# Two blocks of TensorE's turn swapped in the hybrid passes of a graph network kernel

### What is the reference?

```python
for l in range(W1.shape[0]):
    h = _leaky(x @ W1[l] + b1[l]) @ W2[l] + b2[l]
    e = _leaky(edge_attr @ We1[l] + be1[l]) @ We2[l] + be2[l]
    msg = h[src] * e * dot_scale[l]
    agg = jax.ops.segment_sum(msg, dst, num_segments=n)
    out = x + agg * res_w[l]
    ...
```

### Which lines change?

TensorE's turn calls `add_up` of unit n ahead of `edge_features` of unit n+2. The instructions, their waits and their buffers stay what they are; the same functions run in another order on TensorE's queue.

```diff
                         expand(w_later)
                     if w_ahead and w_ahead.near:
                         hidden_layer(w_ahead)
+                    if w:
+                        add_up(w)
                     if w_later and w_later.near:
                         edge_features(w_later)
-                    if w:
-                        add_up(w)
 
                 pe.sem_inc(s_added, AHEAD)
                 for pos in range(-4, 0):
```

### What does the profiler show before the change?

The page is one execution under the profiler, slowest core; times in us unless marked ns, Lnnn a source line. Parts: engine busy times, 40 slices in busy tenths (PEclk is TensorE's granted clock), DMA queues, the critical chain, the costliest instruction groups (busy, mean ns, idle before and its releaser), DMA issues. The chain is left out here.

```text
span 15357.1 us, 413725 instructions
## 1 busy us (share of the span) xinstructions
PE 11318.4 (74%) x130288; PEld 10331.1 (67%) x130582; DVE 9695.1 (63%) x18669; ACT 7111.4 (46%) x13428; POOL 9229.6 (60%) x9383
## 2 busy tenths in 40 slices
PE   0488887699465878787777777767776777777585
PEld 0366765588455878787677677767776776677485
DVE  8788887577897232323566766676666667666624
ACT  0244442122365555554455455545554555555454
POOL 0377777677585757575455565555565555655474
PEclk9899998555567999999999899989998999999798
DMA  3244443222376656565444344434443443444464
GB/s 111 65 125 125 125 126 93 58 80 80 109 245 216 199 168 199 168 199 161 113 132 131 104 131 131 135 100 132 132 130 103 131 132 102 136 133 135 118 199 121
DMA packets 1358517, 2047.09 MB, mean 133 GB/s; under 512 B 548358, under 2 KB 769158, under 8 KB 1357062
## 3 DMA queue, kind: packets, MB, share of 16 engines
q1 hardware_dynamic: 1009441, 1568.71, 33.0%
q0 software_dynamic: 276480, 306.10, 9.8%
q10 hardware_dynamic: 71280, 155.74, 2.7%
HBM read 1600.25 MB, written 429.35 MB: 132 GB/s over the span
## 5 line engine op out<-in xcount | busy, mean ns | idle before, releaser
L1222 POOL DMA_INDIRECT rows_buf<-feature_table,idx_buf x3680 | 3775.3, 1026 | 2563.5 <-issue 1401.1
L897 POOL DMA_INDIRECT rows_buf<-feature_parts,idx_buf x2176 | 2057.1, 945 | 966.1 <-issue 383.7
L936 ACT ACTIVATE sums_space<-banks 128x384 bf16<-128x384 f32 x3920 | 1661.5, 450 | 1267.1 <-PE banks L953 1228.6
L1355 PE MATMUL banks<-sums_space,tmp 128*128 128x192 bf16 x14210 | 1445.7, 257 | 927.6 <-DVE sums_space L1447 922.6
L953 PE MATMUL banks<-table_parts,tmp 128*128 128x192 bf16 x13720 | 1783.3, 247 | 378.9 <-DMA tmp<-one_hots 378.6
L1355 PEld LDWEIGHTS banks<-sums_space,tmp 128*128 128x128 fp8e4 x14210 | 1277.3, 135 | 1131.0 <-issue 1125.1
L751 POOL DMA_INDIRECT rows_buf<-attention_table,idx_buf x1664 | 1621.7, 975 | 508.9 <-issue 499.4
L966 PE MATMUL banks<-sums_space,tmp 128*128 128x192 bf16 x13720 | 1779.5, 247 | 0.0
L1284 ACT ACTIVATE sums_space<-onehot 128x448 bf16<-128x448 f32 (+1 forms) x1475 | 875.5, 594 | 1923.8 <-DVE onehot L1442 1914.5
L1342 PE MATMUL banks<-table_parts,tmp 128*128 128x64 bf16 x42630 | 1529.0, 198 | 127.3 <-issue 125.7
L1342 PEld LDWEIGHTS banks<-table_parts,tmp 128*128 128x128 fp8e4 x42630 | 1485.3, 102 | 142.9 <-issue 141.0
(11 more groups left out here) (406 smaller groups left out, 21921.0 us busy)
## 6 DMA issues: line engine op xcount, KB each, us to landing
tmp<-one_hots SPq DMA_DIRECT2D x1995, 448.0 KB
attr_buf<-cell_attr SPq DMA_DIRECT2D x1015, 128.0 KB
one_hots<-tmp SPq DMA_DIRECT2D x245, 448.0 KB
far_features<-tmp ACTq DMA_DIRECT2D x368, 256.0 KB
rows_buf<-feature_table,idx_buf POOLq DMA_INDIRECT x3680
gathered_rows<-rows_buf SPq DMA_DIRECT2D x208, 272.0 KB, 2.7
rows_buf<-gathered_rows SPq DMA_DIRECT2D x208, 272.0 KB
attr_buf<-far_features SPq DMA_DIRECT2D x184, 256.0 KB
```

Source lines behind the costliest of these rows:

```text
L897: pool.indirect_dma_start(out=far_rows[:, u, t, :], out_offset=None, in_=table3, in_offset=bass.IndirectOffsetOnAxis(ap=idx_buf[:, u, t:t ...
L936: act.activation(cell_rows[:, q, 0:width], bank[q][:, 0:width], ACT.Copy).then_inc(s_cells_sb, 1)
L1222: pool.indirect_dma_start(out=edge_rows[:, u, t, :], out_offset=None, in_=table, in_offset=bass.IndirectOffsetOnAxis(ap=idx_buf[:, u, t:t ...
L1355: ins = pe.matmul(strip_bank[:, half * 3 * D:(half + 1) * 3 * D], dst_cells[:, w.k, :, j, half], sent[:, w.side, j, :], start=(w.k == 0 an ...
```

### How fast was the old version?

| | |
|---|---|
| time, median of 3 | 15338.79 us (15337.33 to 15343.21) |
| the profiled execution | 15358.79 us, span 15357.1 us |
| TensorE matmul / weight load busy | 11318.4 us (74%) / 10331.1 us (67%) |
| VectorE busy | 9695.1 us (63%) |
| ScalarE busy | 7111.4 us (46%) |
| GpSimd busy | 9229.6 us (60%) |
| mean granted TensorE clock | 0.883 |

### What was predicted before the run?

The ring of VectorE and ScalarE, not TensorE, was taken to bound the hybrid passes. Late features cost 81 us over 1475 turns plus about 30 us at 27 places: 15339 + 111 = 15450 us, range 15340 to 15620.

### Did it help?

The kernel now needs 0.61% more time.

The changed kernel takes 15436.63 us (15424.37 to 15448.24) beside 15339.78 us for the kernel before in the same comparison: ratio 1.0061, 95% interval 1.005 to 1.0072. It is slower by 97 us, where 15450 us was predicted.

What follows compares the result with a forecast made beforehand.

Steps and rivals of the forecast that it cites:

- the ring of VectorE and ScalarE: Hybrid passes: sets the time, not TensorE; near product waits for ScalarE's copied rows in 988 of 1015 cases, 1162.1 us.
- The walk through ten turns: Ten turns (about 43 us) read for features missing their product: estimate 0.055 us a turn, 81 us over 1475 turns.
- The places that were late already: The 27 near products where features already come last: each loses up to 1.2 us more, about 30 us.
- The other side: Features move into the ring's slack, earlier sums release gathers and strip sums sooner: about 15300 us; faster given 0.08.
- the 48 us of waits: Near product (L1413) waiting for TensorE's edge features before the change, 27 cases, 48.0 us; would shrink on the other side.

### Why was the prediction right?

**The cause.** With the sum of unit n put ahead of the features of unit n+2, the features come behind VectorE's low part, the sum's wait for it, and the sum. In three kinds of places they then miss the product that needs them, and VectorE, whose ring with ScalarE sets the pace of the passes, stands still. The near product's waits for features grew from 27 to 365, and all its idle time from 1210.1 to 1300.8 us: 90.7 of the 97 us lost. With the old order put back in just those places (the two of ten turns that make the features of the third and fifth near unit of a strip, the loop's first turn, the turns behind the loop) the kernel took 15333 us beside 15331 us before; with the new order in just those places it took 15438 us, 107 us more, which is the whole loss.

**What bounds the passes.** The prediction put it on the ring of VectorE and ScalarE, though TensorE is the busiest engine with 74%. That held: a far sum done twice in each strip, 960 matmuls more, cost nothing in the old order (15335 beside 15331 us), where it stands behind the features. In the new order, where it stands ahead of them, the same 960 matmuls took the kernel to 15497 us, and the intervals ahead of these products grew by 0.66 us each, which is just what the eight matmuls take. The Trainium skill, page "Perfetto Trace Analysis", section "Identifying the Most-Contended Engine", has one optimize the engine with the highest occupancy first, and judges TensorE by its share of the peak rate and by its weight loads. The weight loads are busy for 67% of this kernel, still more than any other engine, and the doubled sums show that in these turns it is their place and not their number that counts.

**The new chain.** In the changed order a near product, the low part behind it, the sum, the features and the next near product are one chain. Around unit k = 2, the third of the seven near units of a strip (k = 0 to 6), it reads: product at 12161.28, low part at 12162.89, far sum at 12163.81 after a wait of 0.98 us, features at 12164.50, next product at 12165.57. That is 4.29 us, where the ring of VectorE and ScalarE needed 4.00 us in the median of the kernel before. At units k = 0, 1, 3, 5 and 6 the ring is the longer of the two: in the kernel after their features end 0.19 to 1.64 us ahead of their product in the median. The features of unit k = 0 lost 3.0 us of their lead (3.19 us before, 0.19 us left) at no price.

**The walk through ten turns** forecast one delay of 0.3 to 0.4 us, at the unit whose rows it read (k = 2), and one of 0.15 us that it did not place, 0.55 us in ten turns and 81 us over all 1475. There are two such delays, at k = 2 and k = 4, of 0.31 and 0.12 us in the mean, 36.9 and 14.3 us over the loops. The turns behind the loop, whose mixture was not walked and for which the same rate gives 15 us, lost 10.6 us. Together that is 62 us for the 81: the step was right and its size 30% too high, as 0.55 us in ten turns takes the upper end of the first delay and 0.15 us for the second, where 0.43 us were measured.

**The places that were late already** were priced at up to 1.2 us more each, some 30 us for the 27 places where the features came last. The 29.8 us lost at the 25 jumps back of the loops look like that term, and the new order in the loop's first turn alone did cost 28 us (15366 beside 15339 us), but the agreement is luck. Only 10 of the 27 places are at jumps, and they lost 14.4 us. Five are the first product of a pass, and the 12 others (five at units k = 2 behind a jump, seven behind the loop) lost 1.6 us together. The other 15 jumps, not among the 27, lost 15.4 us: their features came 0.12 to 1.50 us ahead of the product, and the sum put ahead of them used that up.

The price of 1.2 us left out the clock as well. At a jump TensorE's instructions stop, in the rows of the kernel after twice, for 2.67 and 2.58 us ended by "issue", and the matmuls behind run at a granted clock of 0.50 (1.2 GHz), so that the sum takes 2.43 us where 1.34 is usual. In the 20 jumps with two gaps the sum put the features back by 2.18 us in the mean, yet the product came only 1.35 us later. The features, which run later now, partly meet the full clock again and take 1.51 instead of 2.02 us, and most of the rest is lead that they had before. The prediction had only the count of the waits and did not say what made them. The Trainium skill, page "Runtime: NRT & Kernel Launch", section "Instruction fetch mechanics", states that a taken branch whose target isn't in the window of pages at hand must wait for its page. The trace agrees in where the first gap lies, at the jump; the second comes nine matmuls later and is absent in the fifth pass, and no run here shows what is fetched.

**The other side**, earlier sums that release gathers and strip sums sooner and shrink the 48 us of waits, did not come. With the new order kept in five of the seven turns in ten that make features there was no gain (ratio 0.9999, 0.999 to 1.0009), and these waits were 54.0 us. The gathers changed what releases them, and GpSimd's idle time ahead of them grew from 2563.5 to 2697.9 us. VectorE did not pay for that: the far products waited 30.4 us for gathered rows before and 31.0 us after.

**What was not foreseen** is that the places depend on each other. With the new order for units k = 2 and k = 4 in the loop alone the kernel lost 70 us, not 50, because TensorE is still behind at the first unit k = 2 after a jump (0.78 us lost there, 0.34 us at most others). In the full change the delay at the jump itself gives it time to catch up: 0.28 us are lost at that unit. So the parts, 28 and 70 us, and 11 us behind the loop, add up to more than the 97 us of the whole.

### What carries over to other kernels?

Two blocks of one engine's queue may be swapped freely only as long as the one that moves back still meets its consumer; read for each kind of turn when the block ends and when its consumer starts, and compare that lead with the time of the block put ahead of it plus the wait ahead of that. On an engine that idles a quarter of the time the place of work in the queue can matter more than its amount: work that nothing on the pacing ring needs soon (here the sums) belongs behind work that it does need, above all behind a wait for another engine. Look at the unrolled body's first turns by themselves, since an engine that falls behind at a jump has little lead there (here 0.19 us in the median ahead of unit k = 1, and 1.69 us where there is no jump).

### What did the runs show of the hardware?

At 20 of 25 jumps back of a loop with 40 unrolled turns TensorE stood still in two gaps ended by "issue", in the kernel after of 2.0 to 3.4 us each, with nine matmuls between them; at the five jumps of the last pass there was one, of 2.7 to 3.2 us. Around one jump its granted clock, 1.00 (2.4 GHz) ahead of the gaps, was 0.60 in the 6 us with nearly all of both, and 0.50 (1.2 GHz) in the 5 us behind, in which it was busy for 4.91 us; it was back at 0.96 in the next 5 us.

From the first near product to the last the granted clock was 0.94 before and 0.95 after, and the slower kernel is the one with the higher clock. The whole stretch, before and then after, in the columns of the stretches above:

```profile
7409.00:14349.00 6940.00, 5293.69 (x74492) 4908.36 (x74492) 4670.92 (x9411) 3518.27 (x6334) 3947.23 (x3790) 0.94 0.46 125
7385.00:14420.00 7035.00, 5265.71 (x74492) 4755.16 (x74492) 4663.65 (x9411) 3515.89 (x6334) 3901.68 (x3791) 0.95 0.46 124
```

Eight further matmuls behind a run of eight (128x192, bf16) took 0.66 us, 83 ns each, while the first eight show as 0.85 us.
